# Routing of a token batch moved from the experts' program into the causal attention two batches on, and a shift put one block later in the combination

## The chip, the cores and the metric

The kernel runs on one core of one Trainium2 chip. Its time is the device time of one execution, in microseconds (us); a smaller time is better. The engines are TensorE (PE in the profile; its weight loads are PEld), VectorE (DVE), ScalarE (ACT), GpSimd (POOL) and SyncE (SP), which issues most transfers.

## What is computed

Sixteen batches of 512 tokens of width 128 pass through two sublayers, each with a layer norm before and after and a residual. The second is a small transformer block: causal attention with 16 heads, then a mixture of 8 experts of which every token takes two.

```
x = x + layernorm(attn(layernorm(x)))            # attn: scores * decay, softmax, 16 heads of 8
z = layernorm(x)
h = z + causal_attention(rmsnorm(z) * g1)        # rotary q and k
n = rmsnorm(h) * g2
probs = softmax(n @ w_router)                    # 8 experts
topw, topi = top_k(probs, 2); topw = topw / sum(topw)
moe = sum over the 2 picks of topw * ((silu(n @ wg) * (n @ wu)) @ wd)
x = x + layernorm(h + moe)
```

## The kernel before, in words

There are two programs, one after the other on all engines, each with a block of instructions for every engine, written out by hand with semaphores between them.

**`attention_program`** (L107) runs a stream of 32 batches: 16 of the first attention (DECAYED, b = 0 to 15), 16 of the causal one (CAUSAL, b = 16 to 31), and one more body (b = 32) that finishes the last. `run_stream` (L128) calls `body` for each batch on every engine; most bodies stand in a hardware loop (`Fori`) of two bodies a turn, here called a turn of the loop. A body has 4 groups of 4 heads, and a group 16 units, so a place in it is written (group, unit), with u the unit; the profile's "groups 3 and 4" of the change's name are g = 2 and 3. In each unit PE makes a score tile whose row maxima DVE takes (L742; 4 tiles in a ring), and a score tile of the group two before, of which ACT takes the exponential (L615; 2 tiles in a ring). POOL masks the exponentials after every fourth unit (L868), and PE sums them with the values (L488). Beside that a body prepares the next batch (norm, transposes, queries and keys, and their split into three bfloat16 parts, which go out and come back as the stacks `near`) and finishes the one before (output product, residual sum y, store of `h`). Everything small that PE makes goes through one PSUM tile, `bank`; `take_bank` (L499) makes PE wait until the last user's result was read. L546 is the key product at (1,14), L928 POOL's sum of the rotated keys at (2,3), L642 and L646 ACT's two splits, of which the key's first stands at (2,7).

**`experts_program`** (L970) has three stages. Routing (L1111 to L1444): for each batch of `h`, n = 0 to 15, a norm (`moments`, `root`, `normalise`), a transpose and router product (`read_in`), two picks by rank (`exponents`, `choose`), their weights (`weigh`), numbering within the experts' regions (`count`, `aim`), and `scatter` (L1532): eight indirect DMAs from POOL that put 128 rows each into `gathered_rows`. Tables then tell which of 39 tiles of 512 rows belongs to which expert, SP writes filler rows behind each region (L1127) and loads the tiles (L1134). The expert stage takes 39 tiles through gate, up and down products. The combination takes for each batch the two returned rows a token (L1142, L1143), sums (`sum_up`, L1491, L1495), takes statistics on DVE (L1510, L1515), 1/sqrt on POOL (L1576, L1580), `shift` on DVE (L1501), scales on ACT (L1289) and adds x1 on POOL (L1571).

## Time and profile before

| | |
|---|---|
| median of 3 runs | 2786.31 us (2782.33 to 2788.38) |
| the profiled execution | 2767.14 us, its span 2765.4 us |
| both attentions, to the last residual sum | 0 to about 2064 us |
| routing, to the experts' first transpose | about 2064 to 2381 us |
| experts, to the last returned rows | about 2381 to 2679 us |
| combination | about 2679 to 2765 us |
| busy over the span | PE 74%, DVE 66%, ACT 56%, POOL 45% |

A row of a timeline gives start, duration, engine, source line, operation, the tile written and those read, and in brackets how long the engine had stood idle and who ended that. A row of windows gives a stretch, its length, busy time and instructions (x) of each engine, PE's granted clock as a share of full speed, the DMA engines' busy share and GB/s.

### The profile page before, as it was taken

How to read it: one execution, taken by the hardware profiler on the slowest of the kernel's cores; microseconds unless marked ns; L12 is line 12 of the kernel's file. 1: busy time of each engine (PE TensorE's matmuls, PEld its weight loads, DVE VectorE, ACT ScalarE, POOL GpSimd, SP SyncE). 2: the span in 40 equal slices, each digit the busy share in tenths (PEclk: the TensorE clock that was granted, in tenths of full speed). 3: DMA queues.
4: the chain of work that ended last, by engine and by line, in shares of the span. 5: the costliest groups of instructions: out<-in, count | busy, mean ns of one | idle time of the engine just before them, and what ended most of it. 6: DMA issues, size and time to landing. Idle time of an engine off the chain costs nothing. (4 is left out here: it accounts for less than half of the span.)

```text
span 2765.4 us, 60471 instructions
## 1 busy us (share of the span) xinstructions
PE 2046.2 (74%) x15467; PEld 879.2 (32%) x15467; DVE 1815.1 (66%) x6236; ACT 1539.5 (56%) x2969; POOL 1234.3 (45%) x2050
## 2 busy tenths in 40 slices
PE   2888888888888888898889888888861111599960
PEld 1233222222222222322222222222221111488850
DVE  3788878787878777676667667666623332466656
ACT  1687777777777777765556556555631111244423
POOL 1354545454545454443334333333314555455556
PEclk9999999999999999998999989998975555799985
DMA  4334444443444444243233423342214000332224
GB/s 117 97 106 111 110 103 113 107 122 99 115 106 106 107 105 105 69 93 75 66 75 87 83 63 70 83 96 63 63 28 168 29 28 30 105 114 89 76 72 141
DMA packets 246413, 248.53 MB, mean 90 GB/s; under 512 B 21750, under 2 KB 216136, under 8 KB 245896
## 3 DMA queue, kind: packets, MB, share of 16 engines
q1 hardware_dynamic: 236968, 225.80, 32.2%
q0 software_dynamic: 9088, 18.89, 2.1%
q8 instruction: 111, 1.82, 0.3%
q14 instruction: 246, 2.02, 0.2%
HBM read 130.95 MB, written 115.20 MB: 89 GB/s over the span
## 5 line engine op out<-in xcount | busy, mean ns | idle before, releaser
L615 ACT ACTIVATE probs<-score_b 128x640 f32<-128x640 f32 (+4 forms) x2048 | 1117.4, 569 | 617.3 <-PE score_b L470 337.6
L742 DVE CUSTOM_DVE_ANT_0 junk<-score_a,decay 128x512 bf16<-128x512 f32 x1024 | 683.1, 686 | 225.9 <-PE score_a L447 213.5
L447 PE MATMUL score_a<-near 48*128 48x512 bf16 x1552 | 602.5, 401 | 228.9 <-DVE maxima L742 156.1
L488 PE MATMUL heads_sum<-probs,values 128*9 128x256 f32 (+3 forms) x6144 | 538.1, 454 | 0.1
L470 PE MATMUL score_b<-near 51*128 51x512 bf16 x1024 | 378.2, 409 | 44.7 <-ACT probs L615 37.6
L447 PEld LDWEIGHTS score_a<-near 48*128 48x128 bf16 x1552 | 144.7, 94 | 768.9 <-DVE maxima L742 532.2
L742 DVE CUSTOM_DVE_ANT_0 junk<-score_a,causal 128x128 bf16<-128x128 f32 (+3 forms) x528 | 252.0, 487 | 171.2 <-PE score_a L447 144.5
L868 POOL TENSOR_SCALAR_AFFINE_SELECT probs<-probs 128x512 f32<-128x512 f32 x256 | 163.5, 639 | 414.6 <-ACT probs L615 414.2
L861 POOL TENSOR_SCALAR_AFFINE_SELECT probs<-probs 128x512 f32<-128x512 f32 x256 | 176.1, 688 | 366.8 <-ACT probs L615 366.7
L464 PE MATMUL score_b<-near 51*128 51x128 bf16 (+3 forms) x1024 | 305.4, 307 | 1.7 <-ACT probs L615 0.4
L466 PE MATMUL score_b<-far 51*128 51x512 bf16 (+3 forms) x1024 | 294.5, 302 | 0.0
L742 DVE CUSTOM_DVE_ANT_0 junk<-score_b,causal 128x128 bf16<-128x128 f32 x496 | 235.3, 487 | 87.5 <-PE score_b L447 84.7
L1562 POOL DMA_INDIRECT returned_rows<-y_out,rows x156 | 152.9, 980 | 148.8 <-DVE y_out L1466 111.4
L1547 POOL DMA_INDIRECT gathered_rows<-picked,target x128 | 129.0, 1008 | 134.0 <-issue 133.2
L488 PEld LDWEIGHTS heads_sum<-probs,values 128*9 128x9 f32 x6144 | 118.2, 90 | 221.0 <-issue 204.9
L1165 PE MATMUL turn_ps<-eye,picked 128*128 128x128 f32 x64 | 17.8, 434 | 228.3 <-DVE picked L1329 228.3
L742 DVE DVE_READ_ACCUMULATOR2_ANT maxima<- 128x1 f32 x2048 | 168.6, 82 | 0.0
L447 PE MATMUL score_b<-near 48*128 48x512 bf16 x496 | 164.3, 402 | 1.6 <-DVE maxima L742 1.1
L863 POOL TENSOR_SCALAR_AFFINE_SELECT probs<-probs 128x512 f32<-128x512 f32 x256 | 163.4, 638 | 0.0
L1282 ACT ACTIVATE gated<-gate_ps 128x512 f32<-128x512 f32 x117 | 69.7, 595 | 156.7 <-PE gate_ps L1206 155.3
L470 PEld LDWEIGHTS score_b<-near 51*128 51x128 bf16 x1024 | 81.6, 94 | 183.3 <-ACT probs L615 157.1
L934 POOL TENSOR_TENSOR parts<-scaled,parts 128x512 bf16<-128x512 f32 x96 | 111.1, 1157 | 51.2 <-ACT parts L646 51.1
(200 smaller groups left out, 3098.9 us busy)
## 6 DMA issues: line engine op xcount, KB each, us to landing
near<-split_terms SPq DMA_DIRECT2D x128, 384.0 KB, 7.9
split_terms<-parts SPq DMA_DIRECT2D x96, 384.0 KB, 3.1
split_terms<-parts SPq DMA_DIRECT2D x96, 256.0 KB, 3.1
far<-split_terms SPq DMA_DIRECT2D x256, 96.0 KB, 2.5
split_terms<-parts SPq DMA_DIRECT2D x96, 128.0 KB, 3.3
rows<-gathered_rows SPq DMA_DIRECT2D x39, 264.0 KB, 2.7
x_in<-in_x SPq DMA_DIRECT2D x32, 256.0 KB, 3.2
rows<-returned_rows SPq DMA_DIRECT2D x32, 256.0 KB, 3.4
```

The source lines that it names most:

```text
L447: nc.tensor.matmul(ps[:, 0:keys], head_rows(par, Q_UP, h, TERM_ROWS)[:, P * qt:P * (qt + 1)], head_rows(par, K_DOWN, h, TERM_ROWS)[:, 0:ke ...
L464: nc.tensor.matmul(ps[:, SEQ - cut:SEQ], head_rows(par, K_DOWN, h, ROWS)[:, keys], head_rows(par, Q_UP, h, ROWS)[:, 0:cut], start=True, st ...
L466: nc.tensor.matmul(ps[:, SEQ:2 * SEQ - P * kt], head_rows(par, K_UP, h, ROWS)[:, keys], head_rows(par, Q_DOWN, h, ROWS)[:, P * kt:SEQ], st ...
L470: nc.tensor.matmul(ps[:, SEQ:2 * SEQ], head_rows(par, K_DOWN, h, ROWS)[:, keys], head_rows(par, Q_UP, h, ROWS)[:, :], start=True, stop=True)\
L488: last = nc.tensor.matmul(heads_sum[32 * j:32 * j + HD + 1, first:end], values[par][:, kt, HEADS_PER_GROUP * g + j, :], probs[:, slot, at: ...
L615: nc.scalar.activation(probs[:, u, 0:wide], score_b[u % 2][:, first:first + wide], ACT.Exp).then_inc(b_exped, 1)
L742: nc.vector.tensor_tensor_reduce(out=junk[:, u % 4, 0:keys], in0=ps[:, 0:keys], in1=table, scale=1.0, scalar=NEG, op0=op, op1=ALU.max, acc ...
L861: nc.gpsimd.affine_select(out=low, in_=low, compare_op=ALU.is_ge, fill=0.0, base=0, pattern=[[0, HEADS_PER_GROUP], [-1, P]], channel_multi ...
L863: nc.gpsimd.affine_select(out=high, in_=high, compare_op=ALU.is_ge, fill=0.0, base=-1, pattern=[[0, HEADS_PER_GROUP], [1, P]], channel_mul ...
L868: nc.gpsimd.affine_select(out=diag, in_=diag, compare_op=ALU.is_ge, fill=0.0, base=0, pattern=[[0, HEADS_PER_GROUP], [1, P]], channel_mult ...
L1547: nc.gpsimd.indirect_dma_start(t["gathered"], bass.IndirectOffsetOnAxis(ap=target[n % 2][:, k, c:c + 1], axis=0), picked[n % 2][k][:, c, : ...
L1562: nc.gpsimd.indirect_dma_start(t["returned"], bass.IndirectOffsetOnAxis(ap=rows[i % 8][:, c, TOKEN_AT:TOKEN_AT + 1].bitcast(U32), axis=0), ...
```

## The change

- The routing of batch c = 0 to 14 leaves the experts' program. It is done in the body of b = c + 18, two batches after the causal attention of batch c, and batch 15 alone is routed where all were. Same operations, with new tiles (`att_...`). Its statistics are taken at the end of the body in which y is made ((3,7) to (3,11), POOL's root at (3,12)).
- In a body the steps stand at fixed units: ACT scales y at (0,4) and (0,6), DVE at (0,5); PE transposes at (0,8) into `bank`, ACT copies; PE's router product at (0,12), also in `bank`; DVE's differences at (0,13), ACT's exponential at (0,15); DVE ranks, picks and weighs at (1,0) to (1,12); PE counts at (1,12), in `bank`; DVE numbers at (1,13) to (2,1); POOL scatters one transfer behind each mask of groups 2 and 3.
- The first two causal bodies behind b = 16 (b = 17 and 18) are written out, and the loop begins with b = 19.
- Six more constants are loaded and four more set-up steps done ahead of the attention.
- In the experts' program h of batches 0 to 14 is loaded beside the tiles rather than before them, the experts' weights are issued straight behind the constants, and `scattered` is waited for once.
- In the combination `shift(n - 1)` stands behind the statistics of batch n, not before them.

```diff
             body(first, 0, kind, DECAYED if first else None, kind)
-            if first == 0:
-                body(1, 1, kind, kind, kind)
-                body(2, 0, kind, kind, kind)
-                first = 2
+            if first == 0 or kind == CAUSAL:
+                body(first + 1, 1, kind, kind, kind)
+                body(first + 2, 0, kind, kind, kind)
+                first += 2
...
+        def routed(b, kp):
+            return kp == CAUSAL and not (isinstance(b, int) and b - 2 < decayed)
...
+            for dst, src in ROUTE_CONSTS:
+                sp.dma_start(dst, src).then_inc(consts_loaded, 16)
...
+                            if (g, u) == (0, 8):
+                                take_bank(ht_taken, c + 1)
+                                pe.wait_ge(picked0, c + 1)
...
+                            if (g, u) == (0, 12):
+                                take_bank(e_in_ready, c + 1)
+                                pe.wait_ge(ht_taken, c + 1)
...
+                            if (g, u) == (1, 12):
+                                take_bank(numbered, 4 * c + 2)
+                                pe.wait_ge(chosen_ready, c + 1)
...
+                if (g, u) == (1, 13):
+                    dve.wait_ge(counted, c + 1)
+                    nc.vector.tensor_tensor(place[:, :, :], place_ps,
+                                            base[:, :].unsqueeze(1).to_broadcast([P, QT, EXPERTS]), ALU.add)\
+                      .then_inc(numbered, 1)
+                    dve.wait_ge(route, k + 9)
+                    for j in range(PICKS):
+                        nc.vector.tensor_tensor(picked[par][j][:, :, WEIGHT_AT], share[:, j, :], total[:, :], ALU.mult)
+                    dve.wait_ge(numbered, 4 * c + 1)
+                    nc.vector.tensor_tensor(base[:, :], base[:, :], total_ps, ALU.add).then_inc(numbered, 1)
...
+            def scatter(c, par, m):
+                k, qt = divmod(m, QT)
+                if m == 0:
+                    for other in range(PICKS):
+                        wait_apart(pool, pool_passed, renamed, c)
+                        last = nc.gpsimd.tensor_copy(picked[par][other][:, :, TOKEN_AT].bitcast(U32), names[:, other, :])
+                    last.then_inc(named, 1)
+                    wait_apart(pool, pool_passed, scattered[1 - par], 64 * (c + par))
...
+                    wait_apart(pool, pool_passed, targets_ready, c + 1)
...
+                nc.gpsimd.indirect_dma_start(
+                    t["gathered"], bass.IndirectOffsetOnAxis(ap=target[par][:, k, qt:qt + 1], axis=0),
+                    picked[par][k][:, qt, :], None, bounds_check=UNUSED - 1, oob_is_err=False)\
+                  .then_inc(scattered[par], 16)
...
+                        if routed(b, kp) and g > 1 and u % 4 == 3:
+                            scatter(b - 2 - decayed, par, 4 * (g - 2) + u // 4)
...
-            for n in range(1, BATCH):
-                wait(sp, h_loaded[n % 2], 16 * (n // 2))
-                sp.dma_start(h_all[:, n, :, :], tokens(t["h"], n)).then_inc(h_loaded[n % 2], 16)
+            for k in range(EXPERTS):
+                sp.dma_start(params[:, PARAMS * k:PARAMS * (k + 1)], t["expert_params"][k]).then_inc(params_loaded, 16)
...
+                    if n < BATCH - 1:
+                        sp.dma_start(h_all[:, n, :, :], tokens(t["h"], n)).then_inc(rest_loaded, 16)
...
             for n in range(BATCH):
                 sum_up(n)
-                if n > 0:
-                    shift(n - 1)
                 dve.wait_ge(second_added, n + 1)
...
-                wait(dve, out_shift, n - 1)
+                wait(dve, out_rstd, n - 1)
                 for c in range(QT):
                     last = nc.vector.bn_aggr(mom2[n % 2][:, c, :], bn2[n % 2][:, c, :])
                 last.then_inc(out_moments, 1)
+                if n > 0:
+                    shift(n - 1)
             shift(BATCH - 1)
```

PE's queue in a causal body inside the loop, around (1,12) to (1,14), before; `wk_f` is the key weight, the names in brackets are the semaphores waited for:

```order
L447 MATMUL score_a<-near 128x512 [waits a_maxed]
L75 REGISTER_ALU
L470 MATMUL score_b<-near 128x512 [waits b_exped]
L478 REGISTER_ALU
L488 MATMUL heads_sum<-probs,values 9x384 [waits b_masked]
L488 MATMUL heads_sum<-probs,values 9x384 x3
L75 REGISTER_ALU
L447 MATMUL score_a<-near 128x512 [waits a_maxed]
L75 REGISTER_ALU
L470 MATMUL score_b<-near 128x512 [waits b_exped]
L546 MATMUL bank<-x_t,wk_f 128x512 [waits ot_taken]
```

The same place now, of which the 14 small products of the count stand just ahead:

```order
L514 MATMUL score_a<-near 128x512 [waits a_maxed]
L88 REGISTER_ALU
L537 MATMUL score_b<-near 128x512 [waits b_exped]
L545 REGISTER_ALU
L555 MATMUL heads_sum<-probs,values 9x384 [waits b_masked]
L555 MATMUL heads_sum<-probs,values 9x384 x3
L88 REGISTER_ALU
L514 MATMUL score_a<-near 128x512 [waits a_maxed]
L88 REGISTER_ALU
L537 MATMUL score_b<-near 128x512 [waits b_exped]
L88 ISA
L613 MATMUL bank<-x_t,wk_f 128x512 [waits att_numbered]
```

The key product stood behind DVE's read of `bank` at (1,10) and now stands behind DVE's numbering at (1,13).

POOL's queue in group 2 of such a body, from the mask at (2,3) to the key's last split at (2,10), before:

```order
L868 AFFINE_SELECT probs<-probs 128x4x128 [waits b_exped]
L928 TENSOR_TENSOR scaled<-scaled 128x512 [waits krot_taken]
L75 REGISTER_ALU
L868 AFFINE_SELECT probs<-probs 128x4x128 [waits b_exped]
L75 REGISTER_ALU
L934 TENSOR_TENSOR parts<-scaled,parts 128x512 [waits part1_ready]
```

And now, from behind the mask at (2,3), with the token names and the first two scatters (`DMA gathered_rows`):

```order
L1126 CAST att_picked_0<-att_names 128x4 [waits att_renamed]
L1126 CAST att_picked_1<-att_names 128x4 [waits att_renamed]
L88 ISA
L1131 TENSOR_SCALAR att_names<-att_names 128x8 [waits att_scattered0,att_named]
L1135 DMA gathered_rows<-att_picked_0,att_target 73216x132 [waits att_targets_ready,att_picked0,att_picked1]
L1190 TENSOR_TENSOR scaled<-scaled 128x512 [waits krot_taken]
L88 REGISTER_ALU
L1097 AFFINE_SELECT probs<-probs 128x4x128 [waits b_exped]
L1135 DMA gathered_rows<-att_picked_0,att_target 73216x132
L88 REGISTER_ALU
L1196 TENSOR_TENSOR parts<-scaled,parts 128x512 [waits part1_ready]
```

The key's sum moved behind the names and one scatter, its last split behind one more. The six other scatters follow the masks at (2,11), (2,15) and those of group 3 in the same way.

## Rows read from the trace of the kernel before

**Rows 1.** Windows: causal attention, routing, combination; start:end, length, PE, PEld, DVE, ACT, POOL
```profile
1190.00:2064.00 874.00, 756.07 (x4943) 238.47 (x4943) 575.62 (x2388) 508.35 (x1222) 321.23 (x654) 0.91 0.32 71
2064.00:2380.70 316.70, 53.88 (x416) 46.04 (x417) 110.55 (x537) 35.87 (x97) 159.95 (x177) 0.50 0.21 71
2679.00:2765.40 86.40, 0.00 (x0) 0.00 (x0) 57.50 (x176) 26.34 (x64) 51.42 (x48) 0.50 0.47 146
```
**Rows 2.** Waits of the routing stage: us in total, times, longest
```profile
PE turn_ps L1165 <- DVE picked L1329: 228.3, 16, 20.2
```
**Rows 3.** Groups of instructions of the routing stage: POOL's scatters
```profile
L1547 POOL DMA_INDIRECT gathered_rows<-picked,target x128 | 129.0, 1008 | 134.0 <-issue 133.2 <-POOL picked L1538 0.8
```
**Rows 4.** Timeline of the routing stage: its start, its end, and landing of filler
```profile
2064.03 0.10 POOL L1521 MEMSET half<- 128x4 f32 x1 [15.24 <-issue]
...
2080.47 0.23 ACT L1259 ACTIVATE e<-e_in 128x32 f32<-128x32 f32 x1 [2.42 <-DVE e_in L1341]
...
2351.45 0.23 ACT L1259 ACTIVATE e<-e_in 128x32 f32<-128x32 f32 x1 [3.67 <-DVE e_in L1341]
...
2356.01 0.17 DVE L1395 CAST target<-share 128x8 uint32<-128x8 f32 x1
...
2361.92 10.01 SPq L1127 DMA_DIRECT2D gathered_rows<-in_filler  x8
...
2377.84 8.06 SPq L1134 DMA_DIRECT2D rows<-gathered_rows  x8
...
2380.70 1.09 PE L1200 MATMUL turn_ps<-eye,rows 128*128 128x128 f32 x4 [26.18 <-issue]
...
DMA to landing us min/median/max: 3.3/3.6/4.0
```
**Rows 5.** Windows of three bodies, each from one residual sum (L727) to the next
```profile
1404.00:1462.00 58.00, 49.40 (x320) 15.34 (x320) 38.15 (x160) 32.72 (x79) 21.28 (x43) 0.91 0.34 75
...
1912.90:1967.10 54.20, 48.42 (x324) 15.42 (x320) 38.26 (x160) 32.96 (x79) 21.29 (x43) 0.94 0.34 77
1967.10:2015.10 48.00, 43.69 (x308) 13.77 (x308) 31.27 (x139) 29.56 (x75) 14.53 (x36) 0.93 0.26 46
```
**Rows 6.** Window of the routing of 16 batches
```profile
2072.20:2356.05 283.85, 53.88 (x416) 46.02 (x416) 104.25 (x512) 35.03 (x96) 145.08 (x160) 0.50 0.18 64
```
**Rows 7.** Windows of groups 0 and 3 of one body
```profile
1529.90:1546.20 16.30, 13.75 (x78) 3.73 (x78) 10.63 (x49) 8.43 (x20) 4.62 (x7) 0.70 0.01 3
...
1572.20:1586.00 13.80, 11.08 (x86) 4.62 (x88) 8.49 (x37) 7.32 (x19) 4.57 (x13) 1.00 0.97 164
```
**Rows 8.** Timeline of the same body: (1,8), (1,13) and (1,14), (2,3) and (2,7)
```profile
1551.73 1.13 PE L542 MATMUL bank<-x_t,wq_rot 128*128 128x512 f32 x2 [0.86 <-ACT max_t L625]
...
1557.47 1.13 PE L546 MATMUL bank<-x_t,wk_f 128*128 128x512 f32 x2
...
1558.48 0.69 DVE L821 TENSOR_TENSOR scaled<-scaled,parts 128x512 f32<-128x512 f32 x1
...
1564.35 1.27 POOL L928 TENSOR_TENSOR scaled<-scaled 128x512 f32<-128x512 f32 x1
...
1565.96 0.61 ACT L642 ACTIVATE parts<-scaled 128x512 bf16<-128x512 f32 x1
```
**Rows 9.** Groups of instructions of the combination, on POOL
```profile
L1571 POOL TENSOR_TENSOR acc<-acc,x_all 128x512 f32<-128x512 f32 x15 | 18.9, 1257 | 0.0
L1576 POOL TENSOR_SCALAR out_small<-out_moments 128x4 f32<-128x4 f32 x14 | 7.7, 551 | 18.2 <-DVE out_moments L1515 18.2
```
**Rows 10.** Instructions of line 1501, the shift: ns min/median/max, first and last start
```profile
L1501 DVE SCALAR_TENSOR_TENSOR out_shift<-out_moments,out_rstd x16: 162/1220/1222, 2687.4 to 2755.3; 128x4 f32<-128x4 f32 x16
```
**Rows 11.** Timeline of the start: the last constant and the engine that waited
```profile
8.33 0.43 SPq L312 DMA_DIRECT2D causal<-in_causal  x1
...
13.55 0.47 PE L423 MATMUL bank<-ident,y 128*128 128x128 f32 x1 [13.55 <-DMA causal<-in_causal]
```
**Rows 12.** Timeline of the last body: POOL's last mask
```profile
2048.15 0.64 POOL L868 TENSOR_SCALAR_AFFINE_SELECT probs<-probs 128x512 f32<-128x512 f32 x1 [2.97 <-ACT probs L615]
```

332 lines of the change are left out of this document (251 added, 81 removed).

## The prediction

> **What bounds the kernel now.** I read the windows by stage first [rows 1]. Of the span of 2765.4 us the causal attention takes the 874 us up to 2064, the routing 316.7 us and the combination 86.4 us. In the routing no engine is full: DVE is busy for 110.55 us, PE for 53.88 us, and the clock granted to PE is 0.50. The reader should see a chain there. The view of waits says which: PE waited 228.3 us for DVE's scaled rows [rows 2], which in turn waited for the scatter of two batches before. The scatters set the pace: 128 of them on POOL, 1.01 us each with 1.05 us idle before each [rows 3]. So the stage is nearly all latency, and what it costs elsewhere is the work itself: per batch, 104.25 / 16 = 6.5 us of DVE, 53.88 / 16 = 3.4 us of PE at half clock, 35.03 / 16 = 2.2 us of ACT, and on POOL 145.08 / 16 = 9.1 us and the gaps between the scatters [rows 6].
>
> The causal attention that is to take this in is not idle. A full body takes 54.2 us, or 58.0 us where the loop turns, with PE busy 48 to 49 us, DVE 38 and ACT 33 [rows 5]. Its engines work in rings of two and four tiles, so which one ends last changes from group to group.
>
> **The change, part by part.** The sum is made against the profiled execution, 2767.14 us. That is 19 us below the median of 2786.31 us, and I carry the same difference over to the median.
>
> *Routing stage.* What is left between the start of the experts' program and the first transpose of a tile is one batch. From the rows [rows 4]: the first exponential of a batch comes at 2080.47, 16.4 us after the start at 2064.03. From an exponential to the targets the last batch took 2356.01 - 2351.45 = 4.6 us. From there the tables and the first filler transfer took 5.9 us, the eight filler issues 10.0 us, the last one's landing 3.6 us, and from the first tile's load to PE's transpose 2380.70 - 2377.84 = 2.9 us. Together 43.4 us. The eight scatters of batch 15, at 1.3 us each, end under the filler. The stage took 316.7 us, so this gives **-273 us**. The loads of h for the other batches, now beside the tiles, I cost at nothing: the expert stage moves 84 GB/s where the combination moves 146 [rows 1], and if that cover is gone I put it at a few us.
>
> *The causal bodies.* Routing falls into the 14 bodies b = 18 to 31 and into the last one. Group by group:
> - Group 0: PE gets the transposes and the router product. All of PE's added work is 3.4 us at half clock, some 1.7 us at full, and PE's queue is nearly back to back, so 1.7 us are on the path.
> - Group 1: the key product of PE at (1,14) started at 1557.47, while DVE came out of its own (1,13) work only at 1558.48 + 0.69 = 1559.2 [rows 8]. PE may run ahead of DVE there today. With `bank` held by the count it has to wait for that, and then for DVE's numbering, four small operations of 104.25 / 512 = 0.2 us: to 1559.9. That is 2.5 us. Behind PE's wait stand both score products, so ACT and DVE wait as well. The ranks at (1,0) to (1,7) I cost at nothing, as DVE has idle time in these units.
> - Group 2: POOL's key sum ended at 1564.35 + 1.27 = 1565.6, and ACT wanted it at 1565.96 [rows 8], a slack of 0.3 us. Three name operations (0.3 us each, an estimate) and one scatter (1.3 us) now stand ahead of it: ACT stands 1.9 us at (2,7), with its exponentials behind it, and next late is the split that goes out as the next batch's keys.
> - Group 3: statistics on DVE, POOL's root and four scatters: 0.3 us.
>
> The sum is 6.4 us a body. A second way to the same number: the body that prepares no next batch takes 48.0 us, 6.2 us less than its neighbour, for 38.26 - 31.27 = 7.0 us less of DVE work [rows 5]; by that ratio 6.5 us more of DVE work cost 5.8 us. I take 6.4, since the new waits are counted in it. The bounds are 1.7 us, PE's work alone with everything else under it, and 6.5 + 3.4 + 2.2 = 12.1 us, all engines in turn. So **+90 us** (24 to 169).
>
> *The loop.* One turn fewer, at 58.0 - 54.2 = 3.8 us [rows 5]: **-4 us**. *Start.* Six more constants are issued before the last one [rows 11] at 0.43 us and a small gap each, and PE waits for the last: **+3 us**. *Last body.* POOL's last mask ends at 2048.8 [rows 12]; names, eight scatters and a landing take another 13.5 us, to 2062.3, near the 2064.03 at which the block ended: **+2 us**, below nothing only if its masks come early.
>
> *Combination.* POOL sets the step, and stands idle 18.2 us in 14 steps for DVE's moments [rows 9], because DVE does the shift first, which takes 1.22 us instead of 0.16 [rows 10], as long as POOL's own 1.26 us sum beside it [rows 9]. With the shift behind the moments this idle time can go, 18 us at most. DVE's own 57.50 us over 16 batches, 3.6 us a step [rows 1], then become the bound where a step is now 4.6: 15 steps by 1.0 us, **-15 us**. As a low end I keep half of POOL's idle time, 9 us.
>
> By the Trainium skill (SBUF — State Buffer, "Who interferes with whom") a DVE instruction with two SBUF inputs and a GpSimd instruction that reads SBUF hold the shared port in turn, each for its whole length. The trace agrees for the shift, 1.22 us beside a sum and 0.16 us without [rows 10]. By the rule DVE's two sums exclude POOL as well, a step could hardly fall under 4 us, and the part would be about -9 us.
>
> Together: 2767.1 - 273 + 90 - 4 + 3 + 2 - 15 = 2570 us, that is -197 us, and against the median 2786.3 - 197 = **2589 us**.
>
> **The rivals.**
> 1. *Routing is hidden.* DVE has 54.2 - 38.3 = 16 us idle in a body, and a PE that is delayed once lets DVE catch up, so the delays of groups 0 to 2 may not add. Then 1.7 us a body remain: 24 instead of 90 us, 2523 us. Against it speak the two places above, where the slack is negative or 0.3 us. Chance 0.15.
> 2. *The clock falls a second time.* Group 0 of a body ran at a granted clock of 0.70 and took 16.3 us, group 3 at 1.00 took 13.8 us [rows 7]; the level fell to the lower one, 1.2 GHz, right behind PE's wait for the new stacks. A new PE wait of 2.5 us at (1,14) or behind ACT at (2,7) could bring it down again, for another 2.5 us a body, 35 us: 2624 us. For it: the wait is as long as the one that does it today. Against it: a wait of 0.86 us at (1,8) [rows 8] did not drain anything. Chance 0.2.
> 3. *The scatters are held up.* In the routing stage POOL had little beside it; in a body DVE hardly pauses. If each of the eight scatters waits for one DVE operation of 0.69 us and half of that reaches the masks' readers, it is 14 x 8 x 0.69 / 2 = 39 us more: 2628 us. In this program the scatters took 1.01 us in the mean with DVE working through most of their time [rows 3]. Chance 0.06. This is also what the Trainium skill warns of (SBUF — State Buffer, "SBUF: two separate sides"): descriptors of a DMA from GpSimd's queue can't be written while DVE runs a copy or the like in a 2-port mode; such operations stand mostly in groups 0 and 1, the scatters in 2 and 3.
> 4. *Every hand-over drains the rings: slower than before.* Routing adds three users of `bank` and POOL's block ahead of the key sum to queues that run in order. Where the pipeline runs dry at a turn of the loop it costs 3.8 us [rows 5]. Six such drains a body cost 23 us, 14 bodies 326 us, in place of 90: 2786 + 39 = 2825 us. It decides from (197 + 90) / 14 = 20.5 us a body on. Against it: `bank` already has sixteen users in a body, and bodies take 54 us with them. Chance 0.02.
>
> The forecast itself has 0.57.
>
> **How the numbers follow.** 2589 us is the likeliest case. Its own range, with 4.5 to 9 us a body, -9 to -18 us in the combination and some us at the seams, is 2560 to 2630 us. To leave out no more than 2 in 10 the range takes in rivals 2 and 3 and the upper part of rival 1: 2545 to 2645 us. No change, within 0.2% (5.6 us, about what a measurement of this kernel can tell), would need 20 us a body and has 0.01; slower has 0.02 and faster 0.97.
>
> **What would show it.** First transpose of a tile 43 us after the experts' program starts; more than 50 us says that weights or filler land late. Bodies of 60 to 61 us from one residual sum to the next, a PE wait at the key product with DVE's `base` as its releaser of 2 to 3 us, and an ACT wait of about 2 us at the second split of L642's kind. Granted clock 1.00 in groups 1 to 3; below 0.9 speaks for rival 2. Scatters of 1.0 us; 1.5 us and more speak for rival 3. Combination steps of 3.6 us, or 4.0 by the port's rule. The prediction is wrong if a body grows by less than 3 or more than 11 us, since nothing else in the sum is large and uncertain.

## The result

The kernel after takes 2691.82 us in the median (2686.55 to 2698.74, 4 runs), the kernel before 2784.32 us beside it (2761.36 to 2788.38): a ratio of 0.9694, 95% interval 0.9665 to 0.9724. It is faster by some 92 us, and 103 us slower than forecast. The profiled execution has a span of 2695.2 us against 2765.4; the difference is less than 92 us because the profiled execution of before ran 17 us under the median given here, and that of after 5 us above its own. Cut at the places at which I had cut the sum, these 70.2 us fall so:

| | before | after | change | forecast |
|---|---|---|---|---|
| start to the first causal residual sum | 1236.9 | 1253.7 | +16.8 | +3 |
| first to last residual sum, 15 steps | 819.2 | 1019.4 | +200.2 | +90 - 4 |
| last residual sum to the experts' first instruction | 7.9 | 13.0 | +5.1 | +2 |
| routing, to the first transpose of a tile | 316.7 | 42.7 | -274.0 | -273 |
| experts and combination | 384.7 | 366.4 | -18.3 | -15 |

Routing first. Timeline of the kernel after, the experts' first instruction and first transpose:

```profile
2286.08 0.10 POOL L1754 MEMSET half<- 128x4 f32 x1 [7.20 <-issue]
...
2328.76 0.45 PE L1446 MATMUL turn_ps<-eye,rows 128*128 128x128 f32 x1 [23.63 <-issue]
```

That is 42.7 us where 43.4 were forecast, against [rows 4]. In the combination, the instructions of the shift's line, and the group of POOL's `out_small` from 2600 us on:

```profile
L1734 DVE SCALAR_TENSOR_TENSOR out_shift<-out_moments,out_rstd x16: 128/146/916, 2635.8 to 2686.1; 128x4 f32<-128x4 f32 x16
```
```profile
L1804 POOL TENSOR_SCALAR out_small<-out_moments 128x4 f32<-128x4 f32 x16 | 6.7, 421 | 12.4 <-DVE out_moments L1746 12.1
```

The shift takes 0.15 us in the median where it took 1.22 [rows 10], and first to last it is 50.3 us, 3.35 a step, against 67.9 us, 4.53 a step. POOL still stands for the moments, 12.1 us in 16 steps.

What is left is the causal bodies. Windows from one residual sum to the next (two full bodies of the loop, the last full one, the one that prepares no batch), and of twelve bodies together, from the third sum to the fifteenth (columns as in rows 1 and, at the end, PE's granted clock, DMA share, GB/s):

```profile
1393.90:1463.10 69.20, 60.36 (x346) 19.00 (x346) 45.23 (x192) 35.30 (x87) 31.86 (x54) 0.75 0.26 65
1463.10:1539.10 76.00, 62.43 (x346) 19.90 (x346) 45.18 (x191) 34.87 (x86) 33.12 (x58) 0.73 0.31 70
...
2101.40:2166.40 65.00, 53.55 (x346) 17.59 (x346) 44.88 (x191) 34.81 (x86) 32.46 (x56) 0.89 0.30 73
2166.40:2224.20 57.80, 50.96 (x334) 16.44 (x334) 37.24 (x170) 31.74 (x81) 24.67 (x49) 0.79 0.25 47
```
```profile
1393.90:2224.20 830.30, 698.88 (x4140) 222.33 (x4140) 534.60 (x2271) 416.81 (x1016) 380.14 (x652) 0.78 0.28 67
```

The same twelve bodies of the kernel before, in one window:

```profile
1349.50:2014.40 664.90, 581.49 (x3828) 183.23 (x3828) 453.97 (x1887) 392.65 (x944) 248.74 (x510) 0.92 0.34 74
```

A body went from 55.4 to 69.2 us, 13.8 more, where I had 6.4 and a bound of 12.1. DVE's busy time grew by the 6.7 us of its work. PE's grew by 9.8 us, though its work is 1.7 us at the full clock, and its idle time by 4.0. Windows of one body, cut where the clock changes, show where it is low:

```profile
1616.00:1621.00 5.00, 1.86 (x13) 0.41 (x13) 1.27 (x7) 0.88 (x3) 2.81 (x7) 0.93 0.45 136
1621.00:1631.00 10.00, 8.99 (x43) 2.67 (x43) 5.14 (x28) 7.07 (x17) 3.92 (x5) 0.52 0.01 3
1631.00:1638.00 7.00, 5.66 (x37) 1.99 (x38) 4.74 (x19) 1.95 (x8) 0.65 (x2) 0.76 0.00 0
1638.00:1653.00 15.00, 11.06 (x88) 3.61 (x80) 11.76 (x50) 7.87 (x19) 5.26 (x10) 1.00 0.13 37
1653.00:1660.00 7.00, 5.32 (x19) 1.28 (x19) 4.14 (x13) 1.75 (x6) 1.51 (x2) 0.60 0.00 0
1660.00:1671.00 11.00, 8.90 (x56) 2.72 (x56) 6.55 (x30) 6.96 (x16) 7.80 (x15) 0.94 0.23 85
1671.00:1678.00 7.00, 7.00 (x40) 3.28 (x34) 3.34 (x14) 2.41 (x6) 4.41 (x9) 0.53 0.59 170
1678.00:1689.00 11.00, 10.30 (x78) 3.58 (x78) 9.19 (x40) 6.83 (x18) 6.32 (x9) 0.99 1.07 187
```

The clock goes to its lower level four times: behind the wait for the stacks, as before; again around (0,12); behind (1,14); and in the last third of group 2. In the twelve bodies it is at the lower level in 44 stretches, where the kernel before has 12, one a body. PE's waits in the twelve bodies (us in total, times, longest):

```profile
PE score_b L537 <- ACT probs L709: 33.2, 69, 2.3
PE bank L613 <- DVE expert_base L916: 20.4, 11, 1.9
PE bank L652 <- DVE o L1015: 15.4, 12, 1.3
PE bank L660 <- DVE o L1015: 12.9, 12, 1.1
PE bank L645 <- ACT max_t L719: 10.0, 12, 1.0
PE score_a L514 <- DMA near<-split_terms: 9.4, 7, 2.6
```

In the twelve bodies of the kernel before, the wait for the stacks is larger and TensorE waits at none of the four other places:

```profile
PE score_a L447 <- DMA near<-split_terms: 26.3, 12, 3.1
```

The wait of 1.9 us at the key product (L613) is the one I foretold, at 2.5. Those of 1.3 us at the router product (0,12), of 1.1 us at the count (1,12) and of 0.8 us at the transposes (0,8), L645, I had not seen. Rows of the timeline at these places, and at the key's split of (2,7):

```profile
1632.99 1.06 PE L652 MATMUL bank<-att_router,att_h_t 128*128 128x8 f32 x8 [1.34 <-DVE o L1015]
...
1650.90 0.18 PE L660 MATMUL bank<-att_chosen,att_earlier_bf 128*128 128x8 bf16 x1 [1.09 <-DVE o L1015]
...
1654.47 0.16 DVE L916 TENSOR_TENSOR expert_base<-expert_base,bank 128x8 f32<-128x8 f32 x1
1654.68 2.08 PE L613 MATMUL bank<-x_t,wk_f 128*128 128x512 f32 x2 [1.86 <-DVE expert_base L916]
...
1667.88 0.63 ACT L755 ACTIVATE parts<-scaled 128x512 bf16<-128x512 f32 x1 [1.91 <-POOL scaled L1190]
```

ACT's wait is 1.9 us in this body, as forecast, and 1.5 us in the mean of eleven (17.0 us in all); the key product itself takes 2.08 us in place of 1.13 [rows 8], at the low clock. `L1015` is VectorE's read of the head sums at unit 10 of each group, two units ahead of both new steps, (0,12) and (1,12).

### The profile page after: what moved, and what is told of

Read it like the earlier page. It is cut to its first block and busy times, and to the rows that moved or that the text cites. A ratio compares the mean times of both kernels' runs of the same rounds, so it can differ in the third digit from the quotient of the medians.

```text
span 2695.2 us, 59972 instructions
## 1 busy us (share of the span) xinstructions
PE 2152.2 (80%) x15467; PEld 888.2 (33%) x15467; DVE 1808.3 (67%) x6242; ACT 1537.0 (57%) x2969; POOL 1246.0 (46%) x2065
## 5 line engine op out<-in xcount | busy, mean ns | idle before, releaser
L514 PE MATMUL score_a<-near 48*128 48x512 bf16 x1552 | 631.4, 420 | 210.9 <-DVE maxima L967 155.4
L555 PE MATMUL heads_sum<-probs,values 128*9 128x256 f32 (+3 forms) x6144 | 581.7, 485 | 0.1
L537 PE MATMUL score_b<-near 51*128 51x512 bf16 x1024 | 424.4, 459 | 46.9 <-ACT probs L709 42.3
L514 PE MATMUL score_b<-near 48*128 48x512 bf16 x496 | 183.8, 450 | 0.2 <-DVE maxima L967 0.2
L1135 POOL DMA_INDIRECT gathered_rows<-att_picked,att_target x120 | 128.8, 1073 | 31.7 <-issue 31.4
L1464 PEld LDWEIGHTS down_ps<-w_down,hidden 128*128 128x128 f32 x936 | 110.3, 192 | 3.0
```

What stands on the lines that cost most here:

```text
L514: nc.tensor.matmul(ps[:, 0:keys], head_rows(par, Q_UP, h, TERM_ROWS)[:, P * qt:P * (qt + 1)], head_rows(par, K_DOWN, h, TERM_ROWS)[:, 0:ke ...
L537: nc.tensor.matmul(ps[:, SEQ:2 * SEQ], head_rows(par, K_DOWN, h, ROWS)[:, keys], head_rows(par, Q_UP, h, ROWS)[:, :], start=True, stop=True)\
L555: last = nc.tensor.matmul(heads_sum[32 * j:32 * j + HD + 1, first:end], values[par][:, kt, HEADS_PER_GROUP * g + j, :], probs[:, slot, at: ...
L1464: last = nc.tensor.matmul(down_ps[i % 2][:, s, :], hidden[i % 2][:, c, P * s:P * (s + 1)], w[:, c, :], start=(c == 0), stop=(c == HC - 1))
```

## The experiments

The table gives for each kernel its median and that of the kernel before measured beside it, and, from its profile, us a body over the twelve bodies: length, PE busy, time at the low clock ((1 - granted clock) x 2 x length, from windows of 1 us), and the length of three stretches, cut at PE's transposes of the maxima at (0,6), (1,6), (2,6) and (3,6) (mean of the first 11 bodies; "rest" is the stretch from (3,6) over the seam to the next (0,6)). The body's mean holds a twelfth, shorter one, so the four stretches add up to a little more than it. Differences in the text are taken before rounding. The profiled execution of a kernel is one of several and lies up to 13 us from its median, that of before 17 us.

| kernel | us (before) | body | PE | low | (0,6)-(1,6) | (1,6)-(2,6) | (2,6)-(3,6) | rest |
|---|---|---|---|---|---|---|---|---|
| before | | 55.4 | 48.5 | 8.5 | 14.7 | 13.9 | 11.8 | 15.6 |
| after | 2692 (2784) | 69.2 | 58.2 | 29.9 | 19.9 | 21.1 | 15.2 | 14.0 |
| shift_only | 2753 (2777) | 55.6 | 48.9 | 9.7 | 15.0 | 13.9 | 11.8 | 15.5 |
| wait_short | 2815 (2782) | 58.1 | 50.1 | 12.2 | 15.2 | 15.5 | 12.3 | 16.0 |
| wait_long | 2873 (2777) | 60.7 | 51.5 | 15.9 | 15.0 | 19.0 | 12.1 | 15.6 |
| busy_long | 2813 (2777) | 58.0 | 51.0 | 11.1 | 14.9 | 15.8 | 12.2 | 16.0 |
| dve_work | 2809 (2777) | 57.6 | 49.7 | 11.7 | 16.1 | 15.0 | 11.9 | 15.6 |
| pe_free | 2796 (2776) | 56.5 | 50.2 | 10.2 | 15.2 | 14.4 | 11.9 | 15.7 |
| pe_wait | 2850 (2776) | 60.5 | 51.1 | 17.4 | 18.1 | 15.7 | 11.8 | 15.8 |
| pe_work | 2916 (2774) | 63.5 | 54.3 | 20.8 | 20.3 | 16.5 | 11.9 | 15.7 |
| all_work | 2912 (2774) | 64.7 | 55.7 | 23.6 | 20.6 | 17.4 | 11.9 | 16.0 |
| full_work | 2948 (2774) | 65.5 | 55.6 | 22.5 | 20.6 | 17.6 | 13.0 | 15.4 |
| number_early | 2657 (2777) | 66.1 | 55.8 | 21.9 | 20.1 | 17.6 | 15.0 | 14.5 |
| key_sum_first | 2689 (2777) | 68.6 | 57.4 | 29.0 | 20.3 | 20.6 | 13.4 | 15.8 |
| both_early | 2660 (2777) | 66.7 | 55.8 | 23.9 | 20.7 | 17.2 | 13.1 | 16.6 |
| scores_ahead | 2648 (2777) | 65.7 | 55.9 | 21.3 | 18.8 | 18.6 | 14.7 | 14.9 |
| all_three | 2611 (2782) | 64.5 | 56.5 | 23.3 | 18.9 | 16.6 | 13.1 | 16.8 |
| all_warm | 2629 (2782) | 64.2 | 55.3 | 13.1 | 17.5 | 16.2 | 13.1 | 18.4 |
| warm_six | 2606 (2774) | 62.4 | 54.7 | 14.8 | 17.8 | 16.2 | 13.0 | 16.2 |
| warm_before | 2772 (2782) | 55.0 | 49.4 | 5.4 | 14.0 | 14.5 | 11.8 | 15.5 |

**The combination alone (shift_only).**

```diff
                 sum_up(n)
-                if n > 0:
-                    shift(n - 1)
...
                 last.then_inc(out_moments, 1)
+                if n > 0:
+                    shift(n - 1)
```

> The kernel before with the combination's shift put behind the statistics and nothing else. Theory: the combination was sized right and the missing gain lies in the causal bodies, so from the last returned rows to the end the stage takes 71 to 77 us in place of 86.4, and the time falls by 9 to 18 us. Rival (a part of the gain missing in the change is the combination's): the stage stays within 3 us of 86.4. The same run shows whether the pace of the decayed stage (65.8 and 70.8 us a body in the profile before, 67.4 and 72.6 in the profile after, with the same instructions) is set by the change or changes from one execution to the next: theory, it changes from one to the next.

The ratio is 0.9921 (0.9890 to 0.9951), 14 to 31 us less, 24 us in the medians. The shifts go from first to last in 47.8 us, 3.2 us a step, 20 us less than before; from the first load of returned rows to the end the stage takes 66 us against 86:

```profile
L1501 DVE SCALAR_TENSOR_TENSOR out_shift<-out_moments,out_rstd x16: 128/128/914, 2697.3 to 2745.1; 128x4 f32<-128x4 f32 x16
```

The term holds, and is rather larger than the 9 to 18 us that I had given it. The decayed stage took 139.7 us for one pair of bodies and 136.8 us for the next in this one execution, so both paces occur without any change to its instructions.

**What a hold-up of TensorE costs (wait_long, wait_short, busy_long).** The kernel before, with GpSimd's four operations (two in wait_short) and TensorE's wait for them, or, in busy_long, with TensorE's eight products instead:

```diff
+                        if (g, u) == (1, 13) and kn == CAUSAL:
+                            wait_apart(pool, pool_passed, a_scored, 64 * b + UNITS * g + u + 1)
+                            for i in range(4):
+                                last = nc.gpsimd.affine_select(out=pause[:, i, :], in_=pause[:, 4, :], compare_op=ALU.is_ge,
+                                                               fill=0.0, base=0, pattern=[[1, SEQ]],
+                                                               channel_multiplier=-1)
+                            last.then_inc(paused, 1)
...
+                            pe.wait_ge(paused, p - decayed + 1)
...
+                                for i in range(8):
+                                    nc.tensor.matmul(bank[:, :], ident_bf[:, :], blank[:, :], start=True, stop=True)
```

> The kernel before, in which TensorE, in every causal body that prepares keys, waits at the key product of (1,14) for GpSimd, which starts four operations on tiles of its own (0.65 us each) when the score product of (1,13) is done. No engine but GpSimd, idle there, gets work. TensorE then stands about 1.8 us, as long as it does at that place in the kernel after. Theory (a wait that long brings the granted clock down and costs more than itself): a body takes 3.5 to 5 us more, some 55 to 75 us in 15 bodies, and the clock of the stretch behind (1,14) shows 0.50 for 3 to 6 us. Rival (it is the work that costs, waits are taken up by the rings): less than 1.8 us a body, below 27 us, clock 1.00.

> The kernel before, in which TensorE, in every causal body that prepares keys, makes eight products of 128x512 in bfloat16 into the bank tile (0.22 us each, 1.8 us, results thrown away) just ahead of the key product of (1,14). It is kept from the scores as long as wait_long aimed at, but it is busy. wait_long took 96 us more than before, about 5.6 us a body. Theory (the idle stretch brings the granted clock down, and that costs the larger part): here 1.8 us or less a body, 15 to 30 us in 16 bodies, granted clock 1.00 behind (1,14). Rival (holding the scores back drains the rings of VectorE and ScalarE, whatever TensorE does meanwhile): 4 to 6 us a body, 65 to 95 us, as in wait_long.

> wait_long with two operations of GpSimd in place of four. There TensorE stood 3.0 us (expected were 1.8) and a body took 5.6 us more; here it should stand 1.7 us, as long as the eight products of busy_long keep it busy (1.8 us, 2.2 us a body, 36 us in all). Theory (idle time costs more than busy time, by the clock): 3.5 to 5 us a body, 55 to 80 us in all, with slices at clock 0.50 behind (1,14). Rival (the cost goes by the length of the hold-up alone, about 1.2 to 1.9 us for each us): 2 to 3.2 us a body, 32 to 52 us.

Waits of TensorE between 1384 and 2050 us, wait_long first and wait_short second, and two windows of wait_long around one such wait:

```profile
PE bank L550 <- POOL pause L930: 32.8, 11, 3.0
```
```profile
PE bank L550 <- POOL pause L930: 15.4, 11, 1.4
```
```profile
1604.00:1607.00 3.00, 0.01 (x3) 0.00 (x1) 1.90 (x5) 0.28 (x1) 2.77 (x4) 1.00 0.01 3
1607.00:1610.00 3.00, 3.00 (x8) 0.68 (x8) 0.38 (x1) 0.50 (x2) 0.00 (x0) 0.54 0.00 0
```

A wait of 3.0 us costs a body 5.3 us, one of 1.4 us costs 2.7: 1.8 to 1.9 us for each us (by the medians, 96 and 33 us over 16 bodies, 2.0 and 1.5). Being kept busy for 1.8 us costs 2.6, 1.4 for each us (by the medians, 36 us, 1.3). So wait_short came out as its rival said, by the length of the hold-up, and busy_long between its two, above the 1.8 us of its theory and below the 4 of its rival. Holding back the scores costs more than the hold-up even where TensorE works. Behind wait_long's wait ACT and DVE have run dry: in the second window, in which TensorE is back, they are busy for 0.50 and 0.38 us of 3. Standing idle adds a smaller part, with 3.7 us more of low clock in wait_short and 2.6 in busy_long. My expected length of wait_long's wait, 1.8 us, was off, and its cost lies above the range that I gave for it.

**What the work costs without hand-overs (dve_work, pe_work, all_work, full_work).** The kernel before, with the routing's operations of one engine after the other on tiles of their own, at the units of the kernel after, in 15 bodies; the routing stage stays where it was, and nothing reads the added results. TensorE's part:

```diff
+                        if kp == CAUSAL and ka and (g, u) in ((0, 8), (0, 12), (1, 12)):
+                            wait(pe, *free[0])
+                            for qt in range(QT):
+                                if (g, u) == (0, 8):
+                                    nc.tensor.transpose(bank[:, P * qt:P * (qt + 1)], w_x[:, P * qt:P * (qt + 1)], ident[:, :])
...
```

> The kernel before, with VectorE's operations of the routing at the units at which the kernel after has them, in 15 bodies (b = 17 to 31), on tiles of their own: same shapes, no waits for another engine, nobody waits for them. It shows what VectorE's 6.5 us of work cost alone. Theory (the growth of 13.5 us a body is mostly waits and the low clock they bring): 1 to 4 us a body, 15 to 60 us. Rival (work: 5.8 us a body by the ratio of rows 5, and more with a low clock behind it): over 5.5 us a body, over 80 us.

> The kernel before, in which TensorE makes the routing's products at (0,8), (0,12) and (1,12) into the bank tile on tiles of its own in 15 bodies, waiting only until the tile was read; nobody waits for them. 1.7 us of work at the full clock, 3.4 at half. With dve_work (2.2 us a body) this is the next step of a ladder from the kernel before to the kernel after, which takes 13.8 us a body more. Theory (the work of the four engines costs under half of the growth, the hand-overs the rest): 1.7 to 3.4 us a body, mostly between (0,6) and (1,6). Rival (the two early waits for the bank at (0,12) and (1,12), behind VectorE's read, are what costs): 5 us or more a body.

> dve_work and pe_work together with ScalarE's four steps of routing (2.2 us), all on tiles of their own, in 15 bodies. Theory (they lie mostly beside each other in a pipeline that no one holds up): 4 to 6 us a body, less than the 6.4 forecast for work and waits together. Rival (each engine's work adds to a body in which they take turns): 2.2 + 3 + 2.2 us and more, 7.5 us or above, and then more than half of the growth is work.

> all_work with GpSimd's share: behind each mask of groups 2 and 3 about 1 us of masks on tiles of its own in place of a scatter, and three small copies at (2,3), ahead of the key's sum. No transfers. Theory (GpSimd's block matters by the key's sum at (2,3) alone, 1 to 1.9 us, and part of that is hidden by the wait for the stacks): 0.5 to 2 us a body over all_work, in the stretch (2,6) to (3,6). Rival (the masks behind the scatters come late in all of groups 2 and 3): over 3 us. What then still lacks to the 13.8 us of the kernel after is the hand-overs, and the transfers.

VectorE's work, 5.9 us more of its busy time in this run, costs 2.2 us a body, as expected. TensorE's 1.7 us of work, with its waits for the tile, cost 8.1, far above my theory and where its rival had put it (5 us or more). Most of it lies between (0,6) and (1,6), where the 5.5 us more are all that the kernel after has there (5.2). Adding DVE's and ACT's work brings 1.2 us more. all_work, 9.3 us a body, has its rival's number (7.5 or above), but not its mechanism: the engines' costs do not add up, and TensorE's part alone is 8.1 of it. GpSimd's block adds 0.8, as expected, with 1.1 us in (2,6) to (3,6). full_work is 10.1 us a body above before, without a single hand-over of data; 3.7 us of the 13.8 are left for hand-overs and transfers. By the medians full_work is 174 us above before, 11.6 for each of its 15 bodies, and less would be left; but they also hold the pace of the decayed stage, whose pairs of bodies took 140 us in its profile and some 137 in that of before.

**TensorE's products or its waits (pe_wait, pe_free).** pe_wait keeps only the line `wait(pe, *free[0])` of the diff above; pe_free makes the products into the score tile that its unit is about to fill, with no wait of their own.

> The kernel before, in which TensorE only waits, at (0,8), (0,12) and (1,12) of 15 bodies, until the last user of the bank tile has read it (VectorE's read of the head sums at (0,10) and (1,10) in the two latter), and makes no product of routing. pe_work, with the products as well, took 142 us more than before, 8.1 us a body in the stretch measured and 5.6 of it between (0,6) and (1,6). Theory (it is these waits, 1.2 and 1.1 us each, which take away the lead that TensorE has on VectorE): 5 to 8 us a body, 80 to 125 us in all. Rival (the products, at a half clock and in float32, are what costs): under 3 us a body, under 45 us.

> The kernel before with the same products of TensorE at the same units as pe_work, written into the score tile that the unit is about to fill, so that they wait for nothing of their own. Theory (the waits cost, not the products): 1.7 to 3.4 us a body, 25 to 50 us in all, and TensorE's waits at (0,12) and (1,12) gone. Rival (the products cost): 5 to 8 us a body, 80 to 125 us.

TensorE's waits in pe_wait between 1384 and 2050 us; they stand with the next product of the queue (L792 is the read of the head sums):

```profile
PE score_a L447 <- DVE o L792: 26.6, 22, 1.4
```

The waits alone cost 5.1 us a body, 74 us in the medians, the products alone 1.1 us and 20 us: each close to its theory, the medians just under it, and far from its rival. Both together cost 8.1 us, 1.9 more than their sum. Of these 1.9 us the products at a lower clock are only some 0.3, as the router products take 16.5 us in the twelve bodies of pe_work and 12.7 in those of pe_free, and the others the same; what makes the rest is not shown. TensorE's waits for the shared tile at (0,8), (0,12) and (1,12) are the main cause, and these places are not the one that I had priced.

**The kernel after with one hand-over eased (number_early, key_sum_first, both_early, scores_ahead, all_three).** number_early moves the reads of the count from (1,13) to (1,12), ahead of the key's split:

```diff
                     nc.vector.reciprocal(total[:, :], total[:, :]).then_inc(route, 1)
+                    dve.wait_ge(counted, c + 1)
+                    nc.vector.tensor_tensor(place[:, :, :], place_ps,
+                                            base[:, :].unsqueeze(1).to_broadcast([P, QT, EXPERTS]), ALU.add)\
+                      .then_inc(numbered, 1)
+                    dve.wait_ge(numbered, 4 * c + 1)
+                    nc.vector.tensor_tensor(base[:, :], base[:, :], total_ps, ALU.add).then_inc(numbered, 1)
                 if (g, u) == (1, 13):
```

key_sum_first puts names and scatter behind the key's sum:

```diff
-                        if routed(b, kp) and g > 1 and u % 4 == 3:
-                            scatter(b - 2 - decayed, par, 4 * (g - 2) + u // 4)
...
                             nc.gpsimd.tensor_tensor(scaled[:, 1, :], scaled[:, 1, :], scaled[:, 3, :], ALU.add)\
                               .then_inc(scaled_ready, 1)
+                        if routed(b, kp) and g > 1 and u % 4 == 3:
+                            scatter(b - 2 - decayed, par, 4 * (g - 2) + u // 4)
```

scores_ahead puts the bank steps behind the scores of their unit:

```diff
+                        if ka:
+                            score_for_max(b, par, ka, kp, g, u)
+                        if now:
+                            score_minus_max(now, u)
                         if (g, u) == (1, 14) and kn:
                             take_bank(k_taken, p + 1)
...
                         if routed(b, kp):
...
-                        if ka:
-                            score_for_max(b, par, ka, kp, g, u)
-                        if now:
-                            score_minus_max(now, u)
```

> The kernel after, with VectorE's reads of the count (place and base) at (1,12), ahead of the maxima and the key's split of (1,13), in place of behind them. Same work. TensorE's wait at the key product should fall from 1.9 us to under 0.6. Theory: with the wait the fall of the clock behind (1,14) goes too, so 3 to 5 us a body, 40 to 70 us in 14 bodies. Rival (work costs, not the wait): within 1 us a body, under 14 us; second rival (the wait costs only itself): 1.3 us a body, 18 us.

> The kernel after, with GpSimd's sum of the rotated keys at (2,3) ahead of the names and the first scatter, in place of behind them. Same work. ScalarE's wait at the key's split of (2,7), 1.5 to 1.9 us, should go, and with it TensorE's waits of 1.3 and 0.9 us for ScalarE's exponentials behind (2,7). Theory: the fall of the clock in the end of group 2 goes too, 3 to 5 us a body, 40 to 70 us in all. Rival (the scatters cost wherever they stand on GpSimd, as masks come late behind them): within 1 us a body.

> The kernel after with both edits, number_early (median 2657 us) and key_sum_first (2689 us, against 2692 for the kernel after). Theory (the two waits bring the clock down one behind the other; with only one of them gone the other still does it): together more than the sum, 2625 to 2650 us. Rival (they are two separate stretches, and the second one is not paid by the key's split but by masks behind the scatters): the sum, 2650 to 2660 us.

> The kernel after, in which TensorE makes the two score products of a unit ahead of its bank step, at the four places of routing and at the key product of (1,14): the waits for the bank then find VectorE and ScalarE with one more tile to work on. Theory: the waits of 1.0 to 1.3 us at (0,12) and (1,12) fall by about 0.5 us each and that at (1,14) to under 1.3 us, and the clock falls less often: 3 to 6 us a body, 2610 to 2655 us. Rival (the rings were full at these places, since TensorE waits for VectorE's maxima anyway, and nothing changes): 2680 to 2700 us.

> The kernel after with number_early, key_sum_first and scores_ahead together (2657, 2689 and 2648 us each alone, 2660 for the first two, 2692 for none). Theory: the chain from the key's last split over the store and the loads of the stacks to the next body's first score takes 17.3 to 17.9 us whatever the rest does, so what the first two edits gain behind it turns into TensorE's wait at the start of the body and a longer low clock in group 0; only what they gain ahead of the split remains: 2620 to 2645 us. Rival: the gains add, 2600 to 2620 us; other rival: scores_ahead already held what the two others give, 2645 to 2660 us.

number_early takes 3.1 us off a body and 3.5 off its stretch, for a wait of 1.9 us that is gone (0.2 us once in ten bodies). That is theory by the bodies; the medians, 2692 and 2657 us, give 34 us, less than the 40 at which it began. key_sum_first takes 1.9 us off (2,6) to (3,6) and gives 1.8 back over the seam, 0.6 in all and nothing to be told in the median. both_early, 2660 us, is no better than number_early alone. Two rows of its timeline, GpSimd's last split of the key and TensorE's first score of the next body:

```profile
1659.76 1.18 POOL L1196 TENSOR_TENSOR parts<-scaled,parts 128x512 bf16<-128x512 f32 x1
...
1677.33 0.60 PE L514 MATMUL score_a<-near 48*128 48x512 bf16 x1 [3.28 <-DMA near<-split_terms]
```

From one to the other it is 17.6 us. Over the bodies in which TensorE waited for the stacks the median is 17.4 us here, 17.4 in the kernel before and 17.7 in both_early. This is the chain of store and loads of the stacks, and it bounds what comes behind the split. GpSimd still makes the names and two scatters ahead of that split, which so starts no earlier: from the transposes at (0,6) to it, it is 47.1 us here and 47.3 in the kernel after. What was gained ends in the wait: TensorE waited 3.3 us for the stacks in this row, where the longest such wait of the kernel after was 2.6. scores_ahead shortened the waits at (0,12) and (1,12) to 0.7 and 0.4 us at most and took 3.5 us off a body: theory. With all three edits a body takes 64.5 us in the profile, whose execution lies 11 us above the median, and the kernel 2611.3 us in the median, 0.9368 of before (0.9328 to 0.9408), 80 us better than the kernel after. That is below the 2620 to 2645 us of my theory, in the range of the rival by which the gains add.

**Keeping TensorE busy through the wait for the stacks (warm_before, all_warm, warm_six).** Eight, twelve or six thrown-away products at the start of a causal body:

```diff
+                if g == 0 and u == 0 and kind == CAUSAL and kp == CAUSAL:
+                    for i in range(8):
+                        nc.tensor.matmul(ps[:, :], ident_bf[:, :], blank[:, :], start=True, stop=True)
                 if g == 0 and u == 0:
                     pe.wait_ge(near_loaded, 16 * NEAR_LOADS * (b + 1))
```

> The kernel before, in which TensorE, at the start of a causal body, makes eight products of 128x512 in bfloat16 (1.8 us, thrown away) into the score tile that it is about to fill, ahead of its wait for the next batch's stacks (2.1 us in the mean case). More work, none on the path as long as the stacks come later. Theory (it is this wait that brings the clock to 0.50 for the first 9 us of a body): the fall is gone or shorter and group 0 takes 1.5 to 2.5 us less, 2735 to 2755 us. Rival (the clock follows something else, or the stretch behind the wait is bound by ScalarE anyway): within 6 us of before, about 2776; or slower by the bodies in which the stacks came early, up to 2790.

> all_three with twelve thrown-away products (2.6 us) at the start of a causal body, ahead of the wait for the stacks, as in warm_before. Theory: the low clock of group 0, 20 us and more in both_early, falls under 8 us, and a body takes 3 to 6 us less than in all_three: 2560 to 2600 us. Rival (group 0 is bound by the hand-overs of routing, not by the clock): within 1 us a body of all_three.

> all_warm with six thrown-away products in place of twelve. all_warm had 10 us less of low clock a body than all_three and took as long (64.2 and 64.5 us a body): its first stretch was 2.2 us longer, those behind it 2.5 shorter. Theory (twelve products, at a half clock in many bodies, outlast the wait for the stacks; six do not): the first stretch back to 9.5 to 10.5 us and the gain behind it kept in half, 1 to 2 us a body, 2590 to 2605 us. Rival (what the clock gives is taken by the next wait in line, whatever the number): 2605 to 2630 us, no better than all_three.

The low clock falls by 3.1 us a body in warm_before, 10.2 in all_warm and 8.5 in warm_six (the first against before, the two others against all_three). The bodies gain 0.4, 0.3 and 2.0 us. In the medians warm_before is at 0.9969 of before (0.9947 to 0.9991), some 10 us, between its theory and its rival; all_warm, 0.9465 (0.9439 to 0.9490), is 18 us slower than all_three; and warm_six, 0.9409 (0.9371 to 0.9447), can't be told from it, as its rival said. warm_six's profiled execution lies 8 us under its median and that of all_three 11 us above, so part of the 2.0 us is chance. In warm_before some of the gain went to a later stretch: (1,6) to (2,6) is 0.6 us longer.

all_warm can't be read as a price of the clock. In every second body, where the loop turns, TensorE stands idle for 5.3 to 7.2 us ahead of the thrown-away products, and waits for nothing that the profile shows; all_three and warm_six have no such idle time. The DMA queue that carries instructions moved 160 packets in all_warm and 114 in all_three (110 to 115 in every other kernel), and the added ones fall inside the loop. So it is likely that the longer code is loaded anew at each turn. A row at such a turn, TensorE's idle time from 1384 to 2050 us, and the queue's row in all_warm and in all_three:

```profile
1597.60 4.90 PE L514 MATMUL score_a<-blank,ident_bf 128*128 128x512 bf16 x11 [6.92 <-issue]
```
```profile
PE score_a L514 <- issue: 31.8, 10, 7.2
```
```profile
q8 instruction: 160, 2.62, 0.4%
```
```profile
q8 instruction: 114, 1.87, 0.3%
```

In the five full bodies between the turns, which do not have it, all_warm takes 62.0 us where all_three takes 64.5, for 12.3 us less of low clock.

The Trainium skill (TensorE: Matmul & The Clock Gate, "HAM oscillation — how this bites in real kernels") counts half of the time at the lower clock as lost. By that rule the 21.4 us more of low clock in the kernel after would be 10.7 of the 13.8 us. The trace does not agree with it as a price: 8.5 us less gave 2.0, 3.1 us less gave 0.4, and 12.3 us less, in the bodies of all_warm between the turns, gave 2.5.

## Why the prediction was wrong, point by point

- **Routing stage, -273.** Right, -274.0. (Rows 1 do not hold the 84 GB/s that I gave for the expert stage; a window over it, 2380.7 to 2679 us, does.)
- **Combination, -15.** Right in mechanism and nearly in size: the step fell by 1.18 us where I had 1.0, 17.6 us in 15 steps. By the Trainium skill's rule of the shared port (SBUF — State Buffer, "Who interferes with whom") I had a step of 4 us; the trace does not agree, with 3.35 and, in shift_only, 3.2. It does agree for the shift, which takes 0.15 us where it no longer stands beside GpSimd's sum.
- **Start, loop, last body.** The loop's turn is as I took it: in the loop, bodies at a turn take 4.6 us more than the others in the kernel after and 3.5 in before. The last body took 5.1 for 2. Of the 16.8 us up to the first residual sum, where I had 3, some 13 come from the decayed stage, four of whose pairs of bodies took some 140 us against some 137. Both paces occur with the instructions of before; what sets them was not tried and is open.
- **Group 0, "1.7 us are on the path".** This step failed first. The stretch from (0,6) to (1,6) grew by 5.2 us in the kernel after and by 5.5 in pe_work. I priced TensorE's products alone, and left out its waits for `bank`: the router product takes the tile two units behind VectorE's read at (0,10) and waits 1.3 us, the transposes take it two units behind ScalarE's read at (0,6) and wait 0.8.
- **Group 1, 2.5 us.** The wait at (1,14) is there, 1.9 us long, but is worth 3.1 to 3.5 us (number_early), as a hold-up costs more than its length. The count at (1,12) waits 1.1 us for the read at (1,10), which I had left out. VectorE's work, "at nothing", costs 2.2 us a body in dve_work: in its full bodies 1.3 between (0,6) and (1,6), where most of the ranks stand, and 1.1 between (1,6) and (2,6). The stretch from (1,6) to (2,6) grew by 7.2 us.
- **Group 2, 1.9 us.** ACT's wait is 1.5 us in the mean and key_sum_first takes 1.9 us off the stretch, so the size was right, but the gain goes to the wait for the stacks. In exchange the seam is 1.7 us shorter in the kernel after, as TensorE's wait for the stacks fell from 26.3 to 9.4 us in the twelve bodies, which I had not credited. The stretch grew by 3.4.
- **The bounds.** Work of all engines in turn, 12.1 us, is no upper bound. It holds no waits, and each of them costs more than its length. My second way to the number, 5.8 us by the ratio of 7.0 us of DVE work to 6.2 us, agreed with the sum and did not confirm it: the body that it was taken from lacks PE's steps and hand-overs too, and 5.9 us of DVE work alone cost 2.2 (dve_work).
- **The rivals.** Rival 2, the second fall of the clock, did happen, nearly three times a body. I gave it 2.5 us a body; what it costs is open. The profiles give back 0.13 to 0.24 us for each us of low clock taken away (warm_before, warm_six, and all_warm between the turns), which for the 21.4 us that were added makes 3 to 5 us a body, an estimate; the medians of warm_six and all_three show no gain at all. Rival 4's mechanism, waits at hand-overs that drain the rings, is the nearest, at 8.1 (pe_work) to 11.2 us (with number_early's 3.1) a body, up to half of its 23. Its argument against, "`bank` already has sixteen users", was the wrong test: it counts users, and what matters is how close one stands behind the last read. Rival 3 did not happen. Groups of instructions in the twelve bodies, the scatters:

```profile
L1135 POOL DMA_INDIRECT gathered_rows<-att_picked,att_target x96 | 103.0, 1073 | 23.3 <-issue 23.0 <-DVE maxima L967 0.3
```

They take 1.07 us against 1.01 [rows 3].

What stays open: the 9 us a body that all_three still has above before are TensorE's remaining waits (0.7 and 0.4 us), VectorE's 2.2 us, GpSimd's 0.8, and a remainder that no run isolates; how much of it the clock causes rather than follows; and why waits and products together cost 1.9 us more than apart.

## What to carry to other kernels

When a step is put into a queue that runs in order and uses a shared tile, count the units between it and the last reader of that tile on the engine that lags: two units, as here at (0,8), (0,12) and (1,12), or one, as at (1,14), are too few, and TensorE's waits cost some 1.5 to 2 times their length. Price a hold-up by an artificial one at the same place, and price work and waits apart: 1.7 us of products cost 1.1 us alone, their waits for the tile 5.1, both 8.1. And look for the chain that runs beside the engines (here some 17.4 us from split to stacks): an edit that lets it start earlier counts, one that does not turns into another wait. When products are added to keep TensorE busy, look at the loop's turn before reading the result: twelve of them brought an idle stretch of 5.3 to 7.2 us there, six brought none.

## What the hardware showed that I had not expected

Idle stretches of 1.1 to 1.9 us, a few of them a body, went with 30 us a body of TensorE at the lower of its two clock levels, where 8.5 us had been. Six thrown-away products a body took 8.5 us of it away, but little of the time. With twelve of them, TensorE stood idle for 5.3 to 7.2 us at each turn of the loop, beside 160 packets of instructions where there had been 114. An operation on a 128x4 tile on DVE that had taken 1.22 us beside POOL's sum took 0.15 us when it was moved behind the statistics.
